# Second phase of a cross-attention stack: the next pair's preparation in two woven lanes instead of one

### What does this kernel compute?

```python
query = hidden_states @ Wq
hs = _mha(query, enc @ Wk, enc @ Wv)          # 8 heads, 1496 keys: the main loop
ca_q1 = jnp.einsum('btc,th->bch', ca, Wq_ca)  # ca: the last 4 context rows
ca_hs1 = _mha(ca_q1[:, indices, :], residual, residual)   # small attention, 56 keys
ca_hs2 = _mha(ca_hs1 @ Wq, ca @ Wk_ca, ca @ Wv_ca)        # small attention, 4 keys
out = (hs + ca_hs2) @ Wout + b_out + residual
```

### What was edited?

In the second phase, the one lane of the window over a pair's second element becomes two: one with context, queries and maxima of the next pair, from step 2 to step 21, and one with the rest of its small attentions, from step 0 to step 21. TensorE's context no longer waits for the end of the small attentions (`xm_ready`), other than for the phase's first pair. VectorE's first copy of the context (`ctx_hi`) waits instead for the last output matmuls of the pair before that read the old one (`pv_done`).

```diff
-                head, norm = [pre], []
+                head, norm = [pre] if pre else [], []
@@
-                parts, start, tail = [], 0.0, 0
-                if not last:
-                    parts, tail = before(t + 1, pre_b), TAIL
+                lanes = []
+                if not last and t.ph == 1:
+
+                    lanes = [lane(before(t + 1, ()), 2.0, TAIL), lane([pre_b], 0.0, TAIL)]
+                elif not last:
+                    lanes = [lane(before(t + 1, pre_b), 0.0, TAIL)]
                 elif t.ph < 2:
-                    parts, start = [part("pre", side.pre, At(t.ph + 1, 0, ahead=True))], POST + 4.0
-                weave(main(t, 1, last=last), lane(parts, start, tail), apart(side.normalise(t, 0)))
+                    lanes = [lane([part("pre", side.pre, At(t.ph + 1, 0, ahead=True))], POST + 4.0)]
+                weave(main(t, 1, last=last), *lanes, apart(side.normalise(t, 0)))
@@ TensorE, context
-                                pe.wait_ge(*got("xm_ready", t, per("xm_ready", t)))
+                                if t.ph != 1 or t.it == 0:
+                                    pe.wait_ge(*got("xm_ready", t, per("xm_ready", t)))
@@ VectorE, context
+                    if t.ph == 1 and b == 0 and t.it:
+
+                        dve.wait_ge(*got("pv_done", t, -(per("pv_done", t) // 2)))
```

### What does the profiler show before the change?

One profiled execution on the slowest core, in us unless ns is written; L12 is line 12 of the kernel. 1 busy time (PEld: TensorE's weight loads), 2 busy tenths in 40 slices (PEclk: granted clock), 3 DMA queues, 4 the chain that ended last, 5 costly groups with the idle time before them and its releaser, 6 DMA issues.

```text
span 6337.3 us, 92395 instructions
## 1 busy us (share of the span) xinstructions
PE 5771.7 (91%) x34384; PEld 4691.9 (74%) x34384; DVE 2831.6 (45%) x4978; ACT 3120.8 (49%) x7280; POOL 3093.7 (49%) x3472
## 2 busy tenths in 40 slices
PE   7999999999999999988888888899999999999998
PEld 5777777777777777766666666677777777777776
DVE  2444444444444444424555554344444554444452
ACT  1454555545444455544444444255555555555554
POOL 0344444444444444444454455155555555555555
PEclk8899999999999999988999999599999999999998
DMA  2000000000000000000010111000000000000000
GB/s 53 12 15 15 15 15 15 12 15 15 15 15 15 15 15 13 10 19 21 27 28 24 27 28 36 6 18 15 18 15 16 18 21 15 15 15 17 15 19 10
DMA packets 84427, 114.47 MB, mean 18 GB/s; under 512 B 42814, under 2 KB 64682, under 8 KB 83978
## 3 DMA queue, kind: packets, MB, share of 16 engines
q1 hardware_dynamic: 83978, 108.56, 6.0%
HBM read 104.06 MB, written 4.46 MB: 17 GB/s over the span
## 4 chain that ended last, share of the span: by engine, by line
PE 65%; DVE 12%; issue 8%; POOL 7%; ACT 5%; DMA 4%; POOLq 0%; SPq 0%; ACTq 0%; DVEq 0%
PE ps_c L683 13%; PE ps_c L1063 7%; POOL p_lo L1595 6%; PE ps_u L1136 6%; PE ps_s L1121 5%; PE ps_u L1138 5%; PE ps_u L1137 5%; PE ps_s L1123 4%; PE ps_s L1122 4%; PE ps_c L1082 3%; DVE mpiece L1439 2%; DVE uT L1466 2%; DMA w_area<-recs 2%; PE ps_c L889 1%; PE ps_c L863 1%
## 5 line engine op out<-in xcount | busy, mean ns | idle before, releaser
L1595 POOL TENSOR_TENSOR p_lo<-p,p_hi 125x448 fp32r<-125x448 f32 (+2 forms) x2688 | 2716.6, 1018 | 2655.2 <-ACT p_hi L1808 2593.6
L1806 ACT ACTIVATE p<-ps_s 125x448 f32<-125x448 f32 (+2 forms) x2688 | 1324.0, 493 | 2090.9 <-PE ps_s L1123 1973.2
L1439 DVE TENSOR_REDUCE mpiece<-ps_c 125x1 f32<-125x500 f32 (+1 forms) x1984 | 1249.7, 671 | 157.7 <-PE ps_c L1063 141.9
L1808 ACT ACTIVATE p_hi<-ps_s 125x448 fp32r<-125x448 f32 (+2 forms) x2688 | 1317.7, 490 | 0.0
L1136 PE MATMUL ps_u<-p_hi,ctx_hi 125*97 125x448 f32 (+2 forms) x2688 | 1005.0, 374 | 77.8 <-POOL p_lo L1595 71.6
L1121 PE MATMUL ps_s<-q_hi,ctxT_hi 105*125 105x448 f32 (+3 forms) x2688 | 988.7, 368 | 46.3 <-ACT p_hi L1808 26.6
L1063 PE MATMUL ps_c<-ctxT_hi,q_hi 96*125 96x500 f32 (+1 forms) x2112 | 856.2, 427 | 161.2 <-DVE mpiece L1439 71.6
L1122 PE MATMUL ps_s<-q_lo,ctxT_hi 96*125 96x448 f32 (+2 forms) x2688 | 931.2, 346 | 0.0
L1123 PE MATMUL ps_s<-q_hi,ctxT_lo 96*125 96x448 f32 (+2 forms) x2688 | 928.7, 346 | 0.0
L1138 PE MATMUL ps_u<-p_lo,ctx_hi 125*97 125x448 f32 (+2 forms) x2688 | 923.3, 343 | 0.0
L1137 PE MATMUL ps_u<-p_hi,ctx_lo 125*96 125x448 f32 (+2 forms) x2688 | 923.2, 343 | 0.0
(11 more groups left out here) (231 smaller groups left out, 5963.2 us busy)
## 6 DMA issues: line engine op xcount, KB each, us to landing
ctx_raw<-in_ctx SPq DMA_DIRECT2D x96, 562.5 KB
pT<-recs SPq DMA_DIRECT2D x32, 420.0 KB, 3.3
w_area<-recs SPq DMA_DIRECT2D x32, 420.0 KB, 3.3
w_area<-recs SPq DMA_DIRECT2D x32, 168.0 KB, 3.4
cs<-in_ctx SPq DMA_DIRECT2D x192, 6.0 KB, 2.9
x_between<-x_out SPq DMA_DIRECT2D x32, 80.0 KB
x_in<-x_between SPq DMA_DIRECT2D x32, 80.0 KB
w_area<-in_L_xattn_wq SPq DMA_DIRECT2D x2, 800.0 KB, 5.9
```

Source lines behind the costliest of these rows:

```text
L1439: z = V.tensor_reduce(mpiece[0:wide, k, r:r + 1], C(0, wide, n % banks(t), 0, PIECE), AX.X, ALU.max)
L1595: P.tensor_tensor(p_lo[0:kp, k % 3, 0:w], p32[0:kp, k % 2, 0:w], p_hi[0:kp, k % 3, 0:w].bitcast(F32), ALU.subtract).then_inc(*sig("pl_ready"))
L1806: A(p32[0:kp, k % 2, 0:w], ps_s[0:kp, k % 2, 0:w], ACT.Exp, scale=DH[t.ph] ** -0.5)
L1808: A(p_hi[0:kp, k % 3, 0:w], ps_s[0:kp, k % 2, 0:w], ACT.Exp, scale=DH[t.ph] ** -0.5)\
```

### How long did it take before?

| | |
|---|---|
| median of three runs | 6340.44 us (6320.77 to 6346.13) |
| the profiled execution, its own time | 6339.04 us |
| its span | 6337.3 us |
| TensorE busy | 5771.7 us (91%) |
| VectorE busy | 2831.6 us (45%) |
| ScalarE busy | 3120.8 us (49%) |
| GpSimd busy | 3093.7 us (49%) |
| TensorE busy in 3200 to 3400 us (second phase) | 177.20 of 200 us |
| VectorE busy in 3200 to 3400 us | 104.53 of 200 us |

### Did it help?

The kernel now needs 1.3% less time.

The changed kernel took 6251.64 us (median of four runs, 6245.49 to 6259.77) against 6335.92 us before: a ratio of 0.9874, with a 95% interval of 0.9855 to 0.9894. By the ratio that is 80 us less, with 67 to 92 us inside the interval; the two medians lie 84 us apart. Forecast were 45 us, and the range ended at 6258.

A forecast was written before the change was run, and what follows sets the result against it. TensorE was taken to set the second phase's pace; 2.5 us a pair from named waits plus 0.5 us estimated, together 3 us times 15 windows, is 45 us off 6340: 6295 us, range 6258 to 6330.

The forecast's parts named there:

- What bounds the stage: Second phase: TensorE sets the pace, and stops where its matmuls come faster than VectorE can clear the two banks.
- The named waits: Second-element windows: TensorE's waits on q_lo, ctxT_lo and mpiece, 5.0 us in two pairs or 2.5 us a pair, should go.
- 0.5 us a pair for the small attentions and for pauses that no row names: Second-element windows: small attentions get twice the distance (xT waits 1.0 us in two pairs, unnamed pauses); estimated gain 0.5 us.
- A misread window: Main loop over the pair's second element: one window given as 3327.88 to 3365.95, so 38.1 us.
- The transfer of the context: Needed earlier, but its DMA burst ends at about 3322, six microseconds before the window opens, so it should not bind.
- The other side: VectorE's single order holds up mpiece: four new 0.8 us waits a window, nothing gained, 6388 us; slower given 0.08.

### Why was the prediction right in kind and too small?

The main cause is shown: in the 15 windows that the change touches, the main loops over a pair's second element, TensorE stood still less. At a granted clock of 1.00 such a window went from 35.5 to 31.4 us, and all 15 from 542.9 and 546.3 us (two profiles before) to 481.4 and 480.9 us (two after), 62 to 65 us of the 80 us by which the kernel got faster.

- **What bounds the stage.** The prediction held that TensorE sets the pace and that its waits for VectorE are the loss. The first was right: the same 190 instructions at the same clock were done in 31.4 us. The second was half of it: the small attentions, which TensorE does with ScalarE's copies, were worth nearly as much.
- **The named waits.** It put 2.5 us a pair on the waits on q_lo, ctxT_lo and mpiece. With context, queries and maxima spread out over the window, and the small attentions pressed into its first half, it took 33.1 us, 2.4 less than before; with these three alone pressed into the last 10 steps again, it took 33.4 us, 2.0 more than the 31.4 of the changed kernel. So the size was right, but by luck: of the waits that it named only 1.4 us a pair went (q_lo 1.1, ctxT_lo 0.3), while the wait on ctxT_lo ahead of the queries and that on mpiece stayed; the rest came from smaller waits (on mneg among them) and from pauses between the maxima, which are shorter than a matmul's modelled duration, count as busy and stand in no list of waits.
- **The step that failed: 0.5 us a pair for the small attentions and for pauses that no row names.** This term of the sum was mis-sized; it was an estimate, and most of it had no row behind it. With the small attentions alone spread out, a window took 33.4 us, 2.1 less than before; with them alone pressed together again it took 33.1 us, 1.7 more than in the changed kernel, and TensorE then waited 2.0 us for ScalarE's copies (qo, xT, pT). So their distance was worth 1.7 to 2.1 us. The whole window lost 4.1 us: 2.5 of idle time (3.78 to 1.24 us) and 1.6 of busy time, with no matmul taken away. With 4.1 us for 3 the sum is 62 us instead of 45, and the time 6279 by the forecast's own reckoning, inside its range. So this step makes up about 17 of the 43 us by which the forecast missed. Another 4 are the kernel before itself, which took 6340 us when the forecast was made and 6336 beside the changed one; where the rest comes from is mostly the open part at the end of this list.
- **A misread window.** The prediction gave the window as 38.1 us, because it took the scores of the next loop's third tile for those of the first; it was 35.5 us. No term hung on it.
- **The transfer of the context** was held to be no limit, and it was none: it was over six microseconds before the window opened.
- **The other side.** VectorE running both lanes in one order was feared to add four waits of 0.8 us. One wait of 0.2 us in two pairs was new.
- **What stays open.** 80 us were measured (67 to 92), and 62 to 65 are shown; about 15 to 18 are left. The windows over the first element cannot be claimed for the change: their sum was 481.1 and 447.4 us before and 442.4 and 448.9 us after. It goes with how often a product of VectorE there has to wait behind a row of GpSimd's subtractions and takes over 2.5 us: nine and two times before, two and three times after. With those subtractions cut short in both kernels there was no such long product, these windows were alike (432.2 and 430.9 us), and the two kernels still differed by 75 us, 66.6 of it in the second windows. What lies outside all of these windows was 13 us longer in the changed kernel in the first pair of profiles, and 11 us shorter in each of the other two, though the program is the same there; what follows them (the last pair's second loop and the third phase) took from 2389 to 2405 us over all profiles. So a difference of that size comes about by itself, and no run here tells whether any of it belongs to the change.

### What carries over to other kernels?

Two chains of dependent work that use different banks and different inputs can run in lanes of their own across the whole loop: each step then has twice the matmuls of the main loop between itself and the step that it waits for, and here both chains gained about equally. When such a gain is estimated, the list of waits can be too short (2.5 of 4.1 us a window were idle time here): compare the window's length with that of a like window that is already woven well, as pauses inside the modelled durations stand in no list. And before a difference is put down to a change, see whether the windows that it does not touch moved as well; if they did, profile both kernels once more.

### What did the runs show of the hardware?

VectorE's product of two SBUF tensors (96 x 448, float32) takes 0.6 us by itself. When a subtraction of two SBUF tensors on GpSimd (ctx_lo, 125 x 192, or p_lo, 125 x 448) was under way as it started, the product ended about 0.5 us after that subtraction or after a later one of the same row: it took 0.6 to 1.7 us when it stood behind the rest of one operation or little more, and 3.3 to 4.4 us when it was let in only after all of a row of operations without a gap. When it got in behind a ctx_lo that had 0.30 us to go, and 0.25 us ahead of the next p_lo, it took 0.78 us, and that p_lo went from 1.15 to 1.52 us. What decides between one operation and the whole row, no run shows: two products that started at like times behind a ctx_lo with 0.1 us to go took 4.38 us in one profile and 0.62 us in another. The start depends on when a small transfer lands, 9.6 to 10.7 us after the chain of transfers began in most windows, and GpSimd's operation starts at about 10.1 us, so a shift of some 0.2 us can decide whether a window takes 28.5 to 32 or 33 to 36 us (the last pair's is shorter); nine and two of 15 windows were hit in the two profiles before, two and three in the two after. The section "Who interferes with whom" of the page "SBUF — State Buffer" in the Trainium skill states that a VectorE instruction with two SBUF inputs contends with a GpSimd instruction that reads SBUF. The same page of the Trainium skill states in its section "Summary: rules for kernel authors" that the second one to issue is blocked until the first finishes. The trace agrees that the two contend (3.72 us, or 0.78, against 0.6 alone), but shows the wait going on past the first instruction: the p_lo that was under way ended at 3240.56, the product at 3243.72.

One such wait of TensorE, of 3.4 us, costs more than itself: right behind it the granted clock was 0.50, where it was 1.00 in a like window, and 16 matmuls took 4.63 us instead of 2.37. With GpSimd's subtraction made small, which left no long product, the kernel before took 35 us less and the changed one 28 us less.
